# Attention values with V as the weights, two heads side by side in the columns of TensorE, output transposed

## What was changed

The value product swaps its operands: 64 columns of V are the weights, and the 100 columns of the transposed P stream. Head 2c writes partitions 0 to 63 and head 2c+1 partitions 64 to 127 of the same columns of bank 7, and the two heads' products alternate. The output comes out transposed, with 128 partitions and 4 x 100 columns for an entry. The sums' inverses are written by one reciprocal with a broadcast input to 100 x 512, the job "ot" transposes those instead of the output and moves up from pair 1 to pair 0 of the next entry, ScalarE copies them to SBUF (`inverse_t`), and the multiplication with bank 7 gives the transposed output `oT0` (128 x 400), which is split as before.

```diff
-            def values0(g):
-                b, h = divmod(g, H0)
-                if h == 0:
+            def values0(p):
+                b, c = divmod(p, H0 // 2)
+                if c == 0:
                     for i in range(LT):
                         emptied(("v", b, i))
-                pt_wait(g)
-                if h == 0 and b:
-                    pe.wait_ge(normed, b)
+                    if b:
+                        pe.wait_ge(normed, b)
+                pt_wait(2 * p)
+                pt_wait(2 * p + 1)
                 for i, k in enumerate((128, 128, LR)):
-                    m = pe.matmul(bank[7][0:S, h * DH:(h + 1) * DH], PTs[0:k, g % 2, i * S:(i + 1) * S],
-                                  v0[0:k, b % 2, i, h * DH:(h + 1) * DH], start=i == 0, stop=i == LT - 1)
-                m.then_inc(pvd, 1)
+                    for e in range(2):
+                        h = 2 * c + e
+                        m = pe.matmul(bank[7][e * DH:(e + 1) * DH, c * S:(c + 1) * S], v0[0:k, b % 2, i, h * DH:(h + 1) * DH],
+                                      PTs[0:k, e, i * S:(i + 1) * S], start=i == 0, stop=i == LT - 1)
+                        if i == LT - 1:
+                            m.then_inc(pvd, 1)
...
-1: [("k", n, 1), ("k", n, 2)], 2: [("ot", b - 1), ("q", n, 0)],
+1: [("k", n, 1), ("k", n, 2), ("ot", b - 1)], 2: [("q", n, 0)],
...
                 elif name == "ot":
-                    pe.wait_ge(normed, b + 1)
-                    m = turn_rows(dst, osb[:, b % 2, :], 4)
+                    pe.wait_ge(recd, b + 1)
+                    m = turn_rows(dst, inverse, 4)
                 elif name == "wo":
-                    emptied(("ot", b))
+                    pe.wait_ge(otl, b + 1)
...
# ScalarE
+            def out_high(b):
+                act.wait_ge(normed, b + 1)
+                copy(oTh[:, b % 2, :, :], chunks(oT0[:, :], 4)).then_inc(oth, 1)
...
                 elif name == "ot":
-                    copy(oTh[:, s, :, :], chunks(src[:, 0:4 * S], 4)).then_inc(h1, 1)
+                    copy(inverse_t[:, :], src[:, 0:4 * S]).then_inc(e1a, 1)
...
# VectorE
-            def normalise(b):
+            def sums_inverted(b):
                 g0 = b * H0
                 dve.wait_ge(expd, g0 + H0)
-                own_result(dve.reciprocal(esum[:, g0:g0 + H0], esum[:, g0:g0 + H0]))
-                dve.wait_ge(pvd, g0 + H0)
-                dve.tensor_tensor(osb[:, b % 2, :].rearrange(...), bank[7][0:S, :].rearrange(...),
-                                  esum[:, g0:g0 + H0].unsqueeze(2).broadcast_to([S, H0, DH]), ALU.mult).then_inc(normed, 1)
+                dve.reciprocal(inverse[:, :].rearrange("p (h d) -> p h d", d=DH),
+                               esum[:, g0:g0 + H0].unsqueeze(2).broadcast_to([S, H0, DH])).then_inc(recd, 1)
+            def normalise(b):
+                dve.wait_ge(e1a, J1.emptied(("ot", b))[1])
+                dve.wait_ge(pvd, (b + 1) * H0)
+                dve.tensor_tensor(oT0[:, :], bank[7][:, 0:4 * S], inverse_t[:, :], ALU.mult).then_inc(normed, 1)
+            def out_low(b):
+                dve.wait_ge(normed, b + 1)
+                dve.wait_ge(oth, b + 1)
+                dve.tensor_tensor(oTl[:, b % 2, :, :], chunks(oT0[:, :], 4), oTh[:, b % 2, :, :].bitcast(F), ALU.subtract).then_inc(otl, 1)
...
# sums_inverted(b - 1) runs at head 0 of entry b, where normalise(b - 1) was; normalise(b - 1) now at
# head 1, behind that head's jobs; out_high(b - 1) at pair 1 and out_low(b - 1) at head 3 of entry b
```

More of the change, by code:

```diff
@@ L124, in build @@
         esum = sb("esum", [S, HEADS0 + H1])
-        osb = sb("osb", [S, 2, I0])
+        spare = sb("spare", [128, 2, I0])
+        osb = spare[0:S, :, :]
+        inverse, inverse_t = spare[0:S, 0, :], spare[:, 1, 0:4 * S]
         oTh = sb("oTh", [128, 2, 4, S], R)
@@ L179, in build @@
         kT0 = [sb(n, [128, 2, 4, LE], R, early) for n in ("kT0H", "kT0L")]
+        oT0 = sb("oT0", [128, 4 * S], F, early)
         v0 = sb("v0", [128, 2, LT, I0], F, early)
@@ L222, in build @@
                  "j1", "e1a", "e1v", "h1",
-                 "scored", "maxed", "expd", "ptd", "pt_a", "pt_v", "pvd", "normed",
+                 "scored", "maxed", "expd", "ptd", "pt_a", "pt_v", "pvd", "recd", "normed", "oth", "otl",
                  "celld", "own_x", "own_t",
@@ L233, in build @@
          tanh_g, whi, zeroed, biased, wsplit0, wv_split, wo_split, ct_split, st0, rs0, xn0, st1, rs1, xn1, j1, e1a, e1v, h1,
-         scored, maxed, expd, ptd, pt_a, pt_v, pvd, normed, celld, own_x, own_t, cst, crs, cnd, kss, knd, mask_set,
+         scored, maxed, expd, ptd, pt_a, pt_v, pvd, recd, normed, oth, otl, celld, own_x, own_t, cst, crs, cnd, kss, knd, mask_set,
          hx_done, thd, st2, rs2, z2d, ztd, zt_a, zt_v, qkd, vd, sqd, qss, rqd, qknd, qktd, qt_v, kt_a, v_a,
@@ L244, in beside0 @@
             n = b + 1
-            table = {0: [("xt", n), ("x1", b - 2), ("k", n, 0)], 1: [("k", n, 1), ("k", n, 2)], 2: [("ot", b - 1), ("q", n, 0)],
+            table = {0: [("xt", n), ("x1", b - 2), ("k", n, 0)], 1: [("k", n, 1), ("k", n, 2), ("ot", b - 1)], 2: [("q", n, 0)],
                      3: [("gf", b - 2)], 4: [("wo", b - 1), ("gc", b - 2)], 5: [("q", n, 1), ("k", n, 3)],
@@ L262, in left_by @@
                 return "dve"
-            return "act" if key[0] in ("x1", "gf", "gc", "kv", "kt") else "both"
+            return "act" if key[0] in ("ot", "x1", "gf", "gc", "kv", "kt") else "both"
         J1 = Jobs([bank[i] for i in (4, 5, 0, 1, 6, 7, 0, 1)], [bank[6], bank[0], bank[1]],
@@ L632, in _ @@
                 if p:
-                    values0(2 * p - 2)
-                    values0(2 * p - 1)
+                    values0(p - 1)
                 for g in (2 * p, 2 * p + 1):
@@ L637, in _ @@
                         beside(key)
-            values0(HEADS0 - 2)
-            values0(HEADS0 - 1)
+            values0(HEADS0 // 2 - 1)
             def keep_warm(n, free):
@@ L859, in _ @@
                     exps(2 * p + 3)
+                if p > H0 // 2 and p % (H0 // 2) == 1:
+                    out_high(p // (H0 // 2) - 1)
                 for g in (2 * p, 2 * p + 1):
@@ L864, in _ @@
                 beside(key)
+                if key[0] == "ot":
+                    out_high(NB - 1)
             act.wait_ge(hx_done, 1)
@@ L963, in turned @@
                 dve.tensor_copy(PTs[:, g % 2, 0:LT * S], bank[4 + g % 2][:, 0:LT * S]).then_inc(pt_v, 1)
-            def normalise(b):
+            def sums_inverted(b):
                 g0 = b * H0
                 dve.wait_ge(expd, g0 + H0)
-                own_result(dve.reciprocal(esum[:, g0:g0 + H0], esum[:, g0:g0 + H0]))
-                dve.wait_ge(pvd, g0 + H0)
-                dve.tensor_tensor(osb[:, b % 2, :].rearrange("p (h d) -> p h d", d=DH), bank[7][0:S, :].rearrange("p (h d) -> p h d", d=DH),
-                                  esum[:, g0:g0 + H0].unsqueeze(2).broadcast_to([S, H0, DH]), ALU.mult).then_inc(normed, 1)
+                dve.reciprocal(inverse[:, :].rearrange("p (h d) -> p h d", d=DH),
+                               esum[:, g0:g0 + H0].unsqueeze(2).broadcast_to([S, H0, DH])).then_inc(recd, 1)
             def beside(key):
@@ L992, in beside @@
                                              op0=ALU.mult, op1=ALU.subtract).then_inc(e1v, 1)
-                elif name == "ot":
-                    low(key, oTl[:, s, :, :], chunks(src[:, 0:4 * S], 4), oTh[:, s, :, :]).then_inc(e1v, 1)
                 elif name == "wo":
@@ L1044, in _ @@
                 if h == 0 and b:
-                    normalise(b - 1)
+                    sums_inverted(b - 1)
                 if b == 0 and h == 0:
@@ L1072, in _ @@
                     beside(key)
+                if h == 1 and b:
+                    normalise(b - 1)
+                if h == 3 and b:
+                    out_low(b - 1)
                 if b % 2 == 0 and b + 2 < NB and h in (2, 3):
@@ L1092, in _ @@
                     m.then_inc(cnd, 1)
-            normalise(NB - 1)
+            sums_inverted(NB - 1)
             for key in AFTER0:
@@ L1098, in _ @@
                     x1_norm(NB - 1)
-                beside(key)
+                if key[0] == "ot":
+                    normalise(NB - 1)
+                    out_low(NB - 1)
+                else:
+                    beside(key)
             new_cell(NB - 1)
```

## What the kernel has to compute

```python
# x: (8, 100, 256)   ctx_768: (8, 361, 192)   8 heads of 64, INNER = 512
q = (layernorm(x) @ Wq).reshape(B, 100, 8, 64).transpose(0, 2, 1, 3)
k = (ctx @ Wk).reshape(B, 361, 8, 64).transpose(0, 2, 1, 3)
v = (ctx @ Wv).reshape(B, 361, 8, 64).transpose(0, 2, 1, 3)
attn = softmax(einsum('bhid,bhjd->bhij', q, k) * 64 ** -0.5)
out = einsum('bhij,bhjd->bhid', attn, v)
x = x + tanh(g_xattn[0]) * (out.transpose(0, 2, 1, 3).reshape(B, 100, 512) @ Wo + bo)
# then: a gated cell over the 8 entries, an attention of 4 heads, 32 experts (each core for its own entry)
```

## Baseline

| | |
|---|---|
| time, median of 3 runs | 350.97 us (350.11 to 352.82) |
| the profiled execution | 353.43 us, its slowest core's span 351.6 us |
| spans of the 8 cores | 345.4 to 351.6 us |
| PE (matmul) busy | 320.4 us, 91% of the span |
| PEld (weight load) busy | 248.9 us, 71% |
| DVE / ACT / POOL busy | 153.8 / 122.6 / 77.8 us |
| shares of the chain that ended last | PE 79%, DVE 8%, ACT 4%, DMA 4%, issue 3% |
| value products (L497) on that chain | 11%, the largest line |
| value products: records, busy | 384 weight loads 40.1 us, 384 matmuls 44.6 us |

### Its profile

The page is one execution under the profiler, slowest core; times in us unless marked ns, Lnnn a source line. Parts: engine busy times, 40 slices in busy tenths (PEclk is TensorE's granted clock), DMA queues, the critical chain, the costliest instruction groups (busy, mean ns, idle before and its releaser), DMA issues.

```text
span 351.6 us, 5361 instructions; the slowest of 8 cores (345.4 to 351.6 us)
## 1 busy us (share of the span) xinstructions
PE 320.4 (91%) x2016; PEld 248.9 (71%) x2016; DVE 153.8 (44%) x381; ACT 122.6 (35%) x339; POOL 77.8 (22%) x90
## 2 busy tenths in 40 slices
PE   7579798997997999999799999989889888999996
PEld 2467677886996998697499889869865374455544
DVE  3446555466368326464633652533333342422121
ACT  3225243533335334444434445433212130312121
POOL 5462503050216004122400530310250100000000
PEclk9959769997699899999989999969999976999999
DMA  7999511001001000000000000130069990000000
GB/s 149 249 260 316 201 39 43 2 0 44 0 2 42 2 1 4 0 2 0 0 2 2 0 3 2 32 148 2 2 200 330 340 344 41 0 3 0 1 0 12
DMA packets 9725, 24.78 MB, mean 70 GB/s; under 512 B 902, under 2 KB 7210, under 8 KB 8548
## 3 DMA queue, kind: packets, MB, share of 16 engines
q1 hardware_dynamic: 9444, 24.21, 21.9%
q0 software_dynamic: 256, 0.24, 0.9%
HBM read 24.34 MB, written 0.10 MB: 70 GB/s over the span
## 4 chain that ended last, share of the span: by engine, by line
PE 79%; DVE 8%; ACT 4%; DMA 4%; issue 3%; SPq 1%; POOL 1%; DVEq 0%; ACTq 0%; POOLq 0%
PE bank L497 11%; PE bank L737 9%; PE bank L530 7%; PE bank L532 7%; PE bank L515 6%; PE bank L472 6%; PE bank L485 5%; PE bank L473 5%; PE bank L474 5%; PE bank L750 4%; DMA w_raw<-in_w 4%; PE bank L521 2%; ACT P L790 2%; PE bank L604 2%; PE bank L566 2%
## 5 line engine op out<-in xcount | busy, mean ns | idle before, releaser
L790 ACT ACTIVATE P<-bank,nmax 100x361 f32<-100x361 f32 x64 | 35.5, 560 | 37.3 <-DVE nmax L957 37.3
L342 POOL TENSOR_TENSOR RS<-MV,nhalf 100x1 f32<-100x1 f32 x18 | 10.2, 567 | 166.5 <-DVE MV L928 157.9
L497 PEld LDWEIGHTS bank<-v,PTs 128*100 128x100 f32 (+1 forms) x384 | 40.1, 182 | 8.6 <-issue 8.2
L497 PE MATMUL bank<-v,PTs 128*100 128x64 f32 (+1 forms) x384 | 44.6, 271 | 0.0
L963 DVE COPY PTs<-bank 128x300 f32<-128x300 f32 x32 | 15.1, 470 | 63.9 <-PE bank L497 63.9
L737 PE MATMUL bank<-w_raw,yT 128*100 128x512 f32 x72 | 32.3, 593 | 0.0
L530 PE MATMUL bank<-xT,WF 128*128 128x100 f32 x192 | 31.6, 291 | 0.5 <-issue 0.5
L774 ACT ACTIVATE PTs<-bank 128x300 f32<-128x300 f32 (+1 forms) x33 | 14.0, 424 | 51.3 <-PE bank L497 50.8
L957 DVE TENSOR_REDUCE nmax<-bank 100x1 f32<-100x361 f32 x64 | 30.8, 523 | 1.2 <-PE bank L515 1.1
L532 PE MATMUL bank<-cell,WF 128*128 128x100 f32 x192 | 31.1, 287 | 0.0
L530 PEld LDWEIGHTS bank<-xT,WF 128*128 128x128 f32 x192 | 27.9, 209 | 0.6 <-issue 0.6
(11 more groups left out here) (215 smaller groups left out, 623.9 us busy)
## 6 DMA issues: line engine op xcount, KB each, us to landing
w_raw<-in_wmoe SPq DMA_DIRECT2D x9, 1536.0 KB, 18.5
cT<-in_ctx_t SPq DMA_DIRECT2D x8, 362.0 KB, 3.4
WF<-in_wffn SPq DMA_DIRECT2D x1, 2048.0 KB, 19.6
w_raw<-in_w SPq DMA_DIRECT2D x3, 512.0 KB, 10.9
Wlat<-in_wlat SPq DMA_DIRECT2D x1, 768.0 KB, 7.3
X<-in_x SPq DMA_DIRECT2D x1, 600.0 KB
w_raw<-in_wo SPq DMA_DIRECT2D x1, 512.0 KB, 14.4
Wctx<-in_wctx SPq DMA_DIRECT2D x1, 512.0 KB, 7.1
```

The lines of the kernel that those rows point to most:

```text
L497: m = pe.matmul(bank[7][0:S, h * DH:(h + 1) * DH], PTs[0:k, g % 2, i * S:(i + 1) * S], v0[0:k, b % 2, i, h * DH:(h + 1) * DH], start=i == ...
L790: act.activation(P[:, g % 3, 0:L], SBANK[g % AHEAD][0:S, 0:L], ACT.Exp, bias=nmax[:, g:g + 1], accum_out=esum[:, g:g + 1]).then_inc(expd, 1)
```

## Measured

Change in run time: +3.6%.

The changed kernel takes 364.85 us (363.18 to 365.14) against 351.89 us before on the same chip: 1.0365 times the time, 95% interval 1.0306 to 1.0423. It is slower, where 344.5 us had been forecast. The profiled execution took 363.18 us, with a span of 361.4 us.

The account below looks back on a forecast made before the run. TensorE's own time was taken to set the pace: 0.15 to 0.4 us net per pair, times 32, gives 5 to 13 us; less up to 3 us of waits and some lost to other engines, 6 to 7 off: 344.5 us, range 337 to 354.

Parts of the forecast that it names:

- TensorE's own time sets the pace in the attention: Between 60 and 250 us TensorE is busy 179.42 of 190 us, so its own time sets the pace.
- Two heads in the two column halves: Value products, 32 pairs: halves run together, six steps of 88 to 110 ns, 0.53 to 0.66 us instead of 1.06.
- a second change of layout: Behind each pair's value products: a possible new gap before the next weight loads, 0.1 to 0.26 us of it real.
- The wide reciprocal should take about the 691 ns of the old multiplication over 512 elements: On VectorE: the 100 x 512 reciprocal costs about 691 ns like the old multiplication, so VectorE's work hardly changes.
- The longer chain: VectorE's multiplication over 400 comes before the next entry's first values: seven waits up to 0.4 us, giving back up to 3 us.
- The way to the other side: Value products: halves run in turn, records 88 to 110 ns, extra gap stays, 0.1 to 0.5 us per pair; slower 0.16.
- the 6 to 7 that had been taken off: Whole kernel: the net gain in us forecast after give-backs and waits on other engines.

## Looking back

### Why the prediction was wrong

The forecast was 344.5 us, and the kernel took 364.85. The change to the value products did what was foreseen; one term of the sum was too small by a factor of almost five, and that term decided the sign.

- **TensorE's own time sets the pace in the attention: right, as long as VectorE keeps up.** TensorE was busy for 179.42 of 190 us there. That hides how little slack the banks leave: VectorE splits the projections out of three banks in turn, and where it came late TensorE stood: its idle time rose from 31.2 to 49.4 us with the change.
- **Two heads in the two column halves cost 0.53 to 0.66 us per pair instead of 1.06, less 0.1 to 0.26 us for a second change of layout, a net gain of 0.15 to 0.4 us: right, at the upper end, but in part by luck.** The distance from the first weight load to the next product's fell to 0.67 us, gap included, a gain of 0.39 us per pair or 12.5 us over 32 pairs. Behind it two errors cancel in part. The price of a step was taken as 88 to 110 ns from wider weights, and with 64 weight columns it is 57; the halves were taken to overlap fully, and two records together cost 72 ns. With the two heads one after the other the distance was still 0.89 us, so 0.17 us of the gain is the swap of operands alone and only 0.22 us the halves running together.
- **"The wide reciprocal should take about the 691 ns of the old multiplication over 512 elements": the step that failed.** It took 3342 ns, eight times over: 8 x (3342 - 691) = 21.2 us that the sum did not hold. The price had been taken from another operation of the same shape. The old trace had reciprocals, all of them short, and two of their rows together would have shown the price:

```profile
L968 DVE RECIPROCAL esum<-esum 100x8 f32<-100x8 f32 x8 | 1.5, 193 | 0.0
L1133 DVE RECIPROCAL esum<-esum 100x4 f32<-100x4 f32 x1 | 0.2, 166 | 0.0
```

Four more elements cost 27 ns more, 6.75 ns each; carried on to 512 elements that is 193 + 504 x 6.75, about 3.6 us, an estimate. From one element (164 ns) to eight it is 4 ns each, which makes some 2.2 us. Either is several times 691 ns. One row alone does not show it, since most of the 193 ns is there for a single element too.

- **The 21 us do not stay on VectorE.** TensorE's transposes read the reciprocal's result, and the splits that empty TensorE's banks stand behind it in VectorE's order. At one entry's boundary TensorE's weight loads waited 1.83 us, and then TensorE ran at half its clock (1.2 GHz) from 144.78 to about 158 us while always busy; the work up to the next gates took 8.16 us, and 4.56 at the full clock with a cheap reciprocal in its place. In all the wide reciprocal cost some 27 us: 1.0365 times the old time with it, 0.9596 without.
- **The longer chain (transpose the inverses, copy, multiply, and only then the next entry's values) gives back up to 3 us in seven waits of up to 0.4 us: right in size.** With a cheap reciprocal TensorE's waits for that multiplication come to 1.8 us in four, the longest 0.7. Another 2.1 us, which the sum did not hold, are waits of the transposes for the inverses.
- **The way to the other side, column halves running one after the other, about 358 us: the time came near, the mechanism did not.** Even with the two heads one after the other, twelve records cost 0.89 us, gap included, and not the 1.06 to 1.3 that were feared.

The main cause of the outcome is the reciprocal over 100 x 512. With the 8 sums inverted first and spread by a copy (194 + 428 ns), and nothing else altered, the kernel took 339.77 us, 0.960 times the time before instead of 1.037. With nothing but that reciprocal added, the old kernel went from 354.6 to 392.45 us. The gain of 4%, some 14 us, is more than the 12.5 us of the value products and twice the 6 to 7 that had been taken off; the mean granted clock rose with it, from 0.939 to 0.954, and what raised it was not tested.

The Trainium skill ("VectorE: DVE Perf Modes", First, the fixed hardware budget) says that a reciprocal is an iterated divide with a repeat count of 8. The trace fits an operation that spends long on each element: (3342 - 193) / (512 - 8) = 6.2 ns.

### What to carry to other kernels

A cost may be taken from another row only if the operation is the same: the shape alone says little. Two rows of the same operation at different widths give what an element costs. When a small operation is widened by a broadcast, do the expensive one on the small tile and spread its result with a copy. And an engine that is busy for less than half the time can still set the pace, if it empties the buffers that the busiest engine writes.

### What the runs showed of the hardware that was not expected

- A reciprocal of float32 costs 6.2 ns for each element of a partition (3342 ns for 512); a copy of 512 from the same broadcast input took 428 ns in all.
- The distance between short float32 products followed the width of the weight load, not the columns that stream: 110 ns with 128 weight columns and 100 streaming (the gates), 88 ns with 100 and 64 (the old values), about 57 ns with 64 and 100 (the changed values with the two heads one after the other: eleven steps in 0.77 us less the last load's 0.14). The Trainium skill ("TensorE: Matmul & The Clock Gate", LDWEIGHTS (loading the stationary operand)) gives a weight load as columns / 1.2 ns, which makes 107, 83 and 53 ns; the trace agrees to 5 ns in the distance between loads, while the record of a single load is longer (0.14 us for 64 columns).
- With neighbours in different column halves the same twelve loads took 0.54 us, (0.54 - 0.14) / 11 = 36 ns each. Column halves do overlap, but by less than a factor of two here.
- Eight wide reciprocals added to the old kernel, with a result that nothing reads, cost 38 us for 26.8 us of their own time, the granted clock of the attention falling from 0.94 to 0.85.
